# Projection stage of a fused adapter and attention kernel: two low parts of the key weights on VectorE, down and expert products, loads and transpose banks placed anew

### What does this kernel compute?

```python
def adapter(hidden_states, domain_id, ...):          # A = 128, D = 512
    hidden = gelu(einsum('bsd,ad->bsa', hidden_states, down_W) + down_b)
    expert_out = einsum('bsa,boa->bso', hidden, expert_W[idx]) + expert_b[idx][:, None, :]
    hidden = where(valid, expert_out, hidden) + domain_emb[idx][:, None, :]
    x = einsum('bsa,da->bsd', hidden, up_W) + up_b + hidden_states
    return layernorm(x) * ln_gamma + ln_beta

def block(x, gate_score, ...):                       # x: (2, 2048, 512), 16 heads of 32
    h = layernorm(x, gamma1, beta1)
    Q, K, V = h @ Wq + bq, h @ Wk + bk, h @ Wv + bv  # causal attention, softmax
    x1 = x + attention(Q, K, V) @ Wo + bo
    x2 = x1 + gelu(layernorm(x1, gamma2, beta2) @ W1 + b1) @ W2 + b2
    return x + gate_score[:, None, None] * (x2 - x)
```

### What does the change do?

VectorE makes the low parts 2 and 3 of the key weights, and the semaphore waits follow. On GpSimd the other two and the low parts of the third window's input stand at other places. The third and fourth down products stand one key product later, the third before the first transposes of its window and the fourth behind them; the last two expert products stand later too, by one set of transposes and by one key product. ScalarE's and VectorE's steps are placed to match. Gamma and beta are loaded before the second window's transposed input, and the value bias apart from them, behind the key weights; the copy of beta in PSUM is made one row tile later. In the last window the four sets of transposes go to ps_tr and ps_mid in turn, and the last three wait for one evacuation less; in windows 1 and 2 all go to ps_tr as before.

```diff
--- before.py
+++ after.py
@@ -272,6 +272,7 @@
         ids_loaded = sem("ids_loaded")
         small_loaded = sem("small_loaded_a")
         rows_loaded = sem("rows_loaded_a")
+        bv_loaded = sem("bv_loaded")
         up_b_loaded = sem("up_b_loaded")
         down_loaded = sem("down_loaded")
         up_loaded = sem("up_loaded")
@@ -341,7 +342,7 @@
 
         def turned(m, t):
 
-            return ps_tr if m else ps_main[t]
+            return (ps_main[t], ps_tr, ps_tr, (ps_tr, ps_mid)[t % 2])[m]
 
         block = ctx.enter_context(nc.Block())
 
@@ -362,12 +363,13 @@
             sp.dma_start(col[:, :], cols).then_inc(small_loaded, 16)
             sp.dma_start(row[:, R_UP_B, :], rows[:, R_UP_B, :]).then_inc(up_b_loaded, 16)
             load_xn(0)
+            sp.dma_start(row[:, R_LN_G:R_BV, :], rows[:, R_LN_G:R_BV, :]).then_inc(rows_loaded, 16)
             sp.wait_ge(xt_split, 1)
             load_xt(1)
-            sp.dma_start(row[:, R_LN_G:ROWS_A, :], rows[:, R_LN_G:ROWS_A, :]).then_inc(rows_loaded, 16)
             sp.dma_start(w_stage[1], wv.rearrange("(k p) n -> p k n", p=P)).then_inc(w_loaded[1], 16)
             sp.wait_ge(stage_split, 2)
             sp.dma_start(w_stage[0], wk.rearrange("(k p) n -> p k n", p=P)).then_inc(w_loaded[0], 16)
+            sp.dma_start(row[:, R_BV:ROWS_A, :], rows[:, R_BV:ROWS_A, :]).then_inc(bv_loaded, 16)
             load_xn(1)
             sp.wait_ge(xt_split, 2)
             load_xt(2)
@@ -553,22 +555,20 @@
             inverse(0, 2, 1)
             h_lo(0, 1)
             inverse(0, 3, 1)
+            keys_low(0)
             h_lo(0, 2)
-            keys_low(0)
+            keys_low(1)
             h_lo(0, 3)
-            keys_low(1)
             inverse(1, 0, 0)
-            keys_low(2)
+            xt_low(2, 0)
             inverse(1, 1, 0)
-            keys_low(3)
+            xt_low(2, 1)
             inverse(1, 0, 1)
-            xt_low(2, 0)
             inverse(1, 2, 0)
-            xt_low(2, 1)
+            xt_low(2, 2)
             inverse(1, 1, 1)
-            xt_low(2, 2)
+            xt_low(2, 3)
             inverse(1, 3, 0)
-            xt_low(2, 3)
             inverse(1, 2, 1)
             gather_own(0, 0)
             gather_own(0, 1)
@@ -614,10 +614,10 @@
 
         @block.scalar
         def _(act):
-            def xt_high(m):
+            def xt_high(m, halves=(0, 1)):
                 act.wait_ge(xt_loaded, 16 * m)
                 act.wait_ge(down_done, m)
-                for i in range(2):
+                for i in halves:
                     k = slice(i * KD // 2, (i + 1) * KD // 2)
                     nc.scalar.activation(xts[0][:, k, :], xtf[:, k, :], ACT.Copy).then_inc(xt_hi, 1)
 
@@ -698,35 +698,36 @@
             domain_hi(1)
             affine(0, 2)
             normalise(0, 3)
+            xt_high(2, (0,))
             affine(0, 3)
-            xt_high(2)
+            xt_high(2, (1,))
             normalise(1, 0)
+            high((0, "k", 0))
             normalise(1, 1)
-            high((0, "k", 0))
+            high((0, "k", 1))
             gelu(2)
-            high((0, "k", 1))
             affine(1, 0)
             normalise(1, 2)
             high((0, "k", 2))
+            affine(1, 1)
             domain_hi(2)
-            affine(1, 1)
             normalise(1, 3)
+            high((0, "k", 3))
             affine(1, 2)
-            high((0, "k", 3))
 
             xt_high(3)
             affine(1, 3)
             normalise(2, 0)
             normalise(2, 1)
-            gelu(3)
             high((1, "k", 0))
             affine(2, 0)
+            gelu(3)
             normalise(2, 2)
             high((1, "k", 1))
             affine(2, 1)
+            high((1, "k", 2))
             domain_hi(3)
             normalise(2, 3)
-            high((1, "k", 2))
             affine(2, 2)
             high((1, "k", 3))
 
@@ -882,6 +883,11 @@
                     dve.wait_ge(w_loaded[0], 16)
                 nc.vector.tensor_copy(wk_split[0][:, k, :], stage[:, k, :]).then_inc(stage_split, 1)
 
+            def keys_low(k):
+                dve.wait_ge(stage_split, 2 + k + 1)
+                nc.vector.tensor_tensor(wk_split[1][:, k, :], stage[:, k, :], wk_split[0][:, k, :].bitcast(F32),
+                                        ALU.subtract).then_inc(wv_rest_split, 1)
+
             def low(unit):
                 i = turn[unit]
                 n, kind, u = unit
@@ -894,9 +900,11 @@
             def value(unit):
                 n, kind, t = unit
                 dve.wait_ge(main_done, number[unit] + 1)
+                if n == 0 and t == 0:
+                    dve.wait_ge(bv_loaded, 16)
                 if n == 1 and t == 0:
 
-                    dve.wait_ge(w_split, 1 + KD)
+                    dve.wait_ge(w_split, 3)
                 nc.vector.tensor_tensor(v_all[:, n * TT + t, :], ps_main[number[unit] % BANKS][:, :], row[:, R_BV, :],
                                         ALU.add).then_inc(main_free, 1)
 
@@ -950,8 +958,8 @@
             values_low(2)
             norm(0, 2)
             centre(0, 3)
+            values_low(3)
             measure(0, 2, 1)
-            values_low(3)
             norm(0, 3)
             hidden_low(1)
             measure(0, 3, 1)
@@ -959,6 +967,8 @@
                 keys_high(k)
             value((0, "v", 0))
             domain_low(1)
+            keys_low(2)
+            keys_low(3)
             value((0, "v", 1))
 
             residual(1, 0)
@@ -982,10 +992,10 @@
             centre(1, 3)
             measure(1, 2, 1)
             low((0, "k", 0))
-            hidden_low(2)
             norm(1, 3)
             measure(1, 3, 1)
             low((0, "k", 1))
+            hidden_low(2)
             low((0, "k", 2))
             domain_low(2)
             low((0, "k", 3))
@@ -1013,12 +1023,12 @@
             centre(2, 3)
             measure(2, 2, 1)
             norm(2, 3)
-            hidden_low(3)
             low((1, "k", 0))
             measure(2, 3, 1)
             low((1, "k", 1))
+            hidden_low(3)
+            low((1, "k", 2))
             domain_low(3)
-            low((1, "k", 2))
             low((1, "k", 3))
 
             residual(3, 0)
@@ -1099,7 +1109,7 @@
                 for t in range(TT):
                     up_products(t, ps_main[t], False)
                     pe.matmul(ps_main[t][:, :], ident[:, :], xn[0][:, t, :], start=False, stop=True).then_inc(up_done, 1)
-                    if t == 0:
+                    if t == 1:
                         pe.wait_ge(rows_loaded, 16)
                         pe.matmul(ps_beta[:, :], ident[:, :], row[:, R_LN_B, :], start=True, stop=True).then_inc(beta_copied, 1)
 
@@ -1116,7 +1126,7 @@
                 i, bank = TT * m + t, turned(m, t)
                 pe.wait_ge(nrm_done, i + 1)
                 if m:
-                    pe.wait_ge(htf_done, i)
+                    pe.wait_ge(htf_done, i - 1 if m == LAST and t else i)
                 for k in range(KD):
                     last = pe.transpose(bank[:, tile_of(k)], nrm[:, t, k * P:(k + 1) * P], ident[:, :])
                 last.then_inc(tr_done, 1)
@@ -1169,7 +1179,8 @@
                     right = [z[:, :, :] for z in hts[n % 2]]
                     pe.wait_ge(ht_split, TT * n + TT)
                     if n == 0 and u == 0:
-                        pe.wait_ge(w_split, 1 + KD)
+                        pe.wait_ge(w_split, 3)
+                        pe.wait_ge(wv_rest_split, KD + 1)
                 else:
                     left = [z[:, :, u * P:(u + 1) * P] for z in wqs]
                     right = [z[:, :, :] for z in hq]
@@ -1213,12 +1224,12 @@
             main((0, "v", 3))
             up(1, 3)
             main((0, "k", 0))
+            main((0, "k", 1))
             down(2)
-            main((0, "k", 1))
             transposes(1, 0)
             main((0, "k", 2))
+            transposes(1, 1)
             expert(2)
-            transposes(1, 1)
             main((0, "k", 3))
             transposes(1, 2)
 
@@ -1231,13 +1242,13 @@
             main((1, "v", 2))
             up(2, 3)
             main((1, "v", 3))
-            down(3)
             main((1, "k", 0))
             transposes(2, 0)
+            down(3)
             main((1, "k", 1))
             transposes(2, 1)
+            main((1, "k", 2))
             expert(3)
-            main((1, "k", 2))
             transposes(2, 2)
             main((1, "k", 3))
```

### What does the profiler show before the change?

How to read it: one execution, slowest core, us unless ns; L and a number is a source line. 1 busy time by engine, 2 the same in 40 slices (tenths; PEclk the granted TensorE clock), 3 DMA queues, 4 the chain that set the end, 5 groups by cost and what they waited for, 6 DMA issues and landing times. The chain is left out here.

```text
span 489.3 us, 7937 instructions; the slowest of 8 cores (475.5 to 489.3 us)
## 1 busy us (share of the span) xinstructions
PE 441.9 (90%) x2986; PEld 323.6 (66%) x2986; DVE 278.4 (57%) x548; ACT 210.0 (43%) x398; POOL 233.4 (48%) x304
## 2 busy tenths in 40 slices
PE   7688939989988599989999998999999879999996
PEld 6566728868766488644564465457577768888884
DVE  4487943784940079696657655455511657742533
ACT  2347217538293561044336434654662463223210
POOL 1297893866973231045406532580833357646500
PEclk9899979999999989999999997899999999999998
DMA  7992207636058799280357533501201424421003
GB/s 145 271 300 71 84 16 221 114 102 192 34 75 184 201 230 257 82 192 14 66 120 165 117 69 84 131 1 34 78 3 42 157 87 129 85 68 65 0 0 88
DMA packets 35193, 53.51 MB, mean 109 GB/s; under 512 B 3136, under 2 KB 12480, under 8 KB 35152
## 3 DMA queue, kind: packets, MB, share of 16 engines
q1 hardware_dynamic: 35088, 52.91, 43.0%
q0 software_dynamic: 32, 0.07, 0.1%
q10 hardware_dynamic: 34, 0.02, 0.0%
HBM read 40.27 MB, written 12.58 MB: 108 GB/s over the span
## 5 line engine op out<-in xcount | busy, mean ns | idle before, releaser
L1553 ACT ACTIVATE probs<-ps_s 128x512 f32<-128x512 f32 (+9 forms) x172 | 76.5, 511 | 103.8 <-PE ps_s L1691 99.4
L1680 PEld LDWEIGHTS ps_s<-q_stack,k_stack 98*128 98x128 f32 x288 | 47.9, 193 | 26.5 <-ACT probs L1553 20.5
L1680 PE MATMUL ps_s<-q_stack,k_stack 98*128 98x256 f32 (+15 forms) x288 | 64.9, 320 | 0.3 <-ACT probs L1553 0.3
L1588 DVE TENSOR_REDUCE mpart<-ps_m 128x1 f32<-128x512 f32 x72 | 47.6, 688 | 27.2 <-PE ps_m L109 27.0
L109 PE MATMUL ps_m<-k_stack,q_stack 96*128 96x512 f32 x120 | 53.9, 456 | 5.2 <-DMA k_stack<-k_scratch 1.9
L1910 POOL TENSOR_TENSOR w_lo<-w_stage,w_hi 128x512 fp32r<-128x512 f32 x28 | 42.4, 1535 | 30.8 <-ACT w_hi L1935 30.8
L1524 POOL TENSOR_TENSOR pair<-probs 128x480 f32<-128x480 f32 (+3 forms) x48 | 46.7, 1003 | 6.7 <-ACT probs L1553 6.7
L1591 DVE CUSTOM_DVE_ANT_0 junk_b<-ps_m,mask_keys 128x512 bf16<-128x512 f32 x48 | 32.4, 691 | 25.8 <-PE ps_m L109 24.9
L1708 PE MATMUL ps_o<-probs,v_all 128*32 128x256 f32 (+15 forms) x576 | 45.1, 386 | 0.8 <-ACT o_sb L1540 0.8
L1520 POOL COPY pair<-probs 128x128 f32<-128x128 f32 x12 | 3.5, 289 | 78.1 <-ACT probs L1553 52.7
L109 PEld LDWEIGHTS ps_m<-k_stack,q_stack 96*128 96x128 f32 x120 | 23.1, 195 | 24.2 <-DVE mpart L1588 13.1
(11 more groups left out here) (249 smaller groups left out, 1044.1 us busy)
## 6 DMA issues: line engine op xcount, KB each, us to landing
k_stack<-k_scratch SPq DMA_DIRECT2D x48, 256.0 KB, 6.0
k_scratch<-qk_out SPq DMA_DIRECT2D x16, 512.0 KB, 7.3
w_stage<-in_w SPq DMA_DIRECT2D x28, 256.0 KB, 3.2
xn<-in_x SPq DMA_DIRECT2D x4, 1024.0 KB, 12.3
xtf<-in_xt SPq DMA_DIRECT2D x3, 1024.0 KB, 7.8
q_stack<-q_scratch SPq DMA_DIRECT2D x12, 256.0 KB, 7.0
q_scratch<-qk_out SPq DMA_DIRECT2D x4, 512.0 KB, 11.3
xtf<-in_xt SPq DMA_DIRECT2D x4, 256.0 KB, 6.9
```

Of the source, the lines that this page charges most:

```text
L1553: nc.scalar.activation(probs[n % PROBS][:, h:h + together, off:end], scored.rearrange("p (h t) -> p h t", h=together), ACT.Exp, scale=SCAL ...
L1588: nc.vector.tensor_reduce(out, ps[:, :], AX.X, ALU.max).then_inc(unit_free, 1)
L1680: mm = pe.matmul(ps_s[s % SCORE_BANKS][:, at:at + end - off], ks[g % 2][0:MROWS, k // CT, h, k % CT * P:(k % CT + 1) * P], qs[g % 3][0:MRO ...
```

### How long did it take before?

| | |
|---|---|
| median of 3 executions | 486.26 us (486.17 to 488.03) |
| profiled execution, its own time | 491.29 us |
| its span on the slowest core (core 4) | 489.3 us |
| spans of the eight cores | 475.5 to 489.3 us |
| PE busy | 441.9 us, 90% of the span |
| VectorE (DVE) busy | 278.4 us, 57% |
| GpSimd (POOL) busy | 233.4 us, 48% |
| ScalarE (ACT) busy | 210.0 us, 43% |
| DMA | 53.51 MB, mean 109 GB/s |

### Faster or slower?

Change in run time: -2.0%.

The changed kernel took 478.37 us (median of 10 executions), the kernel before 488.12 us beside it on the same chips. The ratio is 0.9802, with a 95% interval of 0.977 to 0.9834: 2% faster. The medians count every execution; the ratio leaves out those in which one die was disturbed.

The account below looks back on a forecast made before the run. TensorE was taken to bound the kernel, held 8.2 us by GpSimd's late low parts; gains of 7.2, 1.8 and 1.2 us, less 1 and 1.2, net 8 us, giving 478.3 us, with 474.5 to 482.5 holding it 8 times in 10.

Parts of the forecast that it names:

- TensorE's wait bounds this stage: Before the third down product: TensorE bounds the kernel here, waiting 8.2 us for GpSimd's low parts of the third window's input.
- all other waits of the first 200 us are short: On TensorE over the first 200 us: its waits are short but for the 8.2 us one.
- 7.2 of the 8.2 us go: Before the third down product: sooner low parts and the second key product remove some 7.2 us of the wait.
- 4 to 5 were estimated: On GpSimd: the last low part of the third window's input comes 4 to 5 us sooner.
- two low parts one place sooner help GpSimd: On GpSimd: its other two key-weight low parts stand one place sooner, part of an input 4 to 5 us sooner.
- 1.8 us come back through the clock: Behind the gap: the clock need not fall, about 1.8 us by the mean of 0.82 over 10 us.
- the first key product's wait of 1.2 us for its weights' low parts goes: At the first key product: its 1.2 us wait for low parts goes too.
- the sooner gamma and beta cost a net 1 us: At the start: a 0.7 us wait goes, but the second window's input and GpSimd's work are delayed, net 1 us lost.
- the two banks and the later expert and fourth down products are worth under 1 us: At the transposes and the later-placed products: the two banks and the expert and later down moves give under 1 us.
- The sum: Whole kernel: 10.2 us of gains, less a net 1 us and some 1.2 us of later waits, net 8 us.
- later waits, forecast at 1.2 us: At work that hangs on layer norms: TensorE arrives sooner, so some 1.2 us come back as waits.

### Why was the prediction right, and what it missed?

**Main cause.** TensorE no longer stands idle for 8.2 us before the third window's down product, and the work behind the wait no longer runs at half clock. With the whole change that wait is 1.6 to 2.2 us in all eight cores. With VectorE's two low parts given back to GpSimd it was 5.4 us, with the down and expert products in their old places 4.4 us, and with only the sooner loads, the banks and steps moved by one place 8.1 us, where the kernel took 0.9958 of the time before (interval 0.9909 to 1.0008). With only loads and banks undone it was 1.6 us, and the kernel took 477.22 us, against 478.37 and 479.24 us of the whole change on other chips. So both moves are needed, and they are the gain. The wait splits between them: from the start of the first key product to the end of GpSimd's last low part of that input it is 11.0 to 11.1 us in the median core of every kernel in which GpSimd makes all four low parts of the key weights, and about 7.2 us where VectorE makes two. That is 3.8 us of the wait, and the second key product ahead of the down product fills 2.8 us. The two kernels that the times compare, without the loads and banks and the whole change, ran on different chips.

**That TensorE's wait bounds this stage** was right: the 8.2 us were on the path, and the first product for the score maxima began at 156.7 and not 167.0 us. That all other waits of the first 200 us are short was misread: core 4 waits 5.4 us before that product, the second longest of its waits, and it counts in the sum below.

```profile
PE ps_tr L109 <- issue: 5.4, 1, 5.4
```

**That 7.2 of the 8.2 us go** was near: 6.0 to 6.6 went. The last low part of the input came 4.2 us sooner in core 4 (65.4 and not 69.7 us) and 5.3 us sooner in the median core, where 4 to 5 were estimated, and the second key product filled 2.8 us. What was left out is that TensorE too comes sooner to this place: the first key product began 1.6 us sooner, so the down product behind it waits that much longer.

**That two low parts one place sooner help GpSimd** did not shorten the wait: with these moves and all four parts still on GpSimd, 8.1 us were left. GpSimd did get ahead, its last low part of the input ending 28.1 us after the first value product and not 30.3. But TensorE got ahead as much, with 17.1 us from the first value product to the first key product and not 19.2. That kernel also had the first half of the input rounded one step sooner, so what GpSimd owes to which move is open. With two parts on VectorE the 28.1 us became 24.3.

**That 1.8 us come back through the clock** was right where the profile of before was taken: the down product took 4.7 us in core 4, with the granted clock at 0.50 (1.2 GHz) for the first 4.0 of them, and 2.9 us at 1.00 (2.4 GHz). With the gap of the kernel before filled with idle products, the down product began 4.1 us later but the first product for the maxima only 2.2, so some 1.9 us came back, while TensorE's waits in between stayed the same (5.5 us, and 5.3 before). It says on the page "TensorE: Matmul & The Clock Gate" of the Trainium skill, section "HAM oscillation — how this bites in real kernels", that idle gaps drop the clock and the next work starts cold; the traces agree, with products every 0.43 us behind the 8.2 us gap and every 0.23 us behind the 2.2 us one.

**That the first key product's wait of 1.2 us for its weights' low parts goes** was right; the row is gone.

**That the sooner gamma and beta cost a net 1 us** was right. The 0.7 us wait for them went, but the second window's input, now queued behind them, took 9.2 us to land in the median core of the whole change and 8.0 with the old loads (11.2 and 7.9 in core 4). GpSimd splits that input ahead of the layer norm's scalars, and TensorE's wait for the first normalised rows rose from 0.9 to 2.3 us in core 4. The first transposes began at 33.1 and 33.3 us in two profiles of the whole change and at 32.0 us with the old loads. The clock has a part in it that the forecast lacked: from 34 to 38 us the granted clock was 0.50 to 0.73 in four of the eight cores with the sooner loads, and 1.00 in all eight with the old ones.

**That the two banks and the later expert and fourth down products are worth under 1 us** was right of the banks: the last window's waits of 0.9 us for an evacuation and 0.5 us for normalised rows became one of 1.6 us for normalised rows. It was too low for the fourth down product: its wait for low parts, 1.4 to 1.5 us in every core before, is gone in all of them. No run put that product or the expert products back alone.

**The sum** was 8 us, and 8.7 us of the median span went, but not by its terms alone. Beyond them came the 1.5 us of the fourth down product and some 1.4 us between the first transposes and the first key product (23.4 and not 26.0 us, of which 1.2 are the wait above); the clock has a part there, at 0.57 to 0.65 from 38 to 42 us in three cores before and in one after. Against them stood later waits, forecast at 1.2 us. The largest is the one before the first product for the maxima, where the kernel waits for the loads of the stacked queries and keys: 0.4 us in the median core before and 2.2 us after. Behind it the granted clock fell in four cores, to 0.66 to 0.83 from 157 to 167 us; in the kernel before it fell so in three, from 167 to 177 us. Of 10.3 us won before that product 9.3 were left where the maxima end and 8.7 at the end; the last 0.6 us was not traced. The predicted 478.3 us meets the measured 478.37 partly by luck: it was reckoned from 486.26 us, and the kernel before measured again had 488.12, so the difference was 9.75 us of medians and not 8, and the terms left out on either side offset each other in part.

### What carries over to other kernels?

When one engine waits long for another, look at both orders: take work off the late engine and put other ready work in front of the wait; here the one gave back 3.8 and the other 2.8 of 8.2 us, and both together 6.5. Count the clock behind the gap as part of its price. A load moved ahead to end a short wait pushes back what is queued behind it; if that feeds an engine whose order puts it before the critical scalars, the start gets later, as here by 1 us. Look as well at the next place where TensorE waits for a load: TensorE came there 10 us sooner, and the wait grew by 1.8 us.

### What was not expected of the hardware?

On one chip the gap had a second price. The kernel before took 496.23 us there, and in 36 of 56 core executions the mean clock was 0.91 to 0.93; in the profile of the change without VectorE's low parts such a core ran at 0.81 from 80 to 230 us and ended 18 us behind another core of the same die with the same gap of 5.4 us. With a gap of 1.6 us, or with the gap filled by idle products, it was 4 of 48 and 4 of 40. These cores always came as a pair of neighbours (0 and 1, 2 and 3, 4 and 5, 6 and 7), so the counts are 18 of 28, 2 of 24 and 2 of 20 pairs. On another chip the kernel before had no core at this mean in 104 core executions, and the kernel with only the sooner loads, the banks and the small moves, with a gap of 8.1 us, had 4 in 80. That the gap raises the odds of such a stretch rests on these counts and on the filled gap; what in the chip decides it, and why the other cores of a die can be spared, stays open.

With the whole change VectorE's two low parts took 3.34 us in core 4, where GpSimd made low parts of its own for most of that time, and 1.28 us in core 6, where it made none meanwhile. The Trainium skill, page "Trainium Architecture — The Big Picture", section "What this means for kernel authors", says that VectorE and GpSimd share a port pair to SBUF under an exclusive lock. The two rows fit that; no run here isolates it.

Core 6's row:

```profile
44.54 1.28 DVE L888 TENSOR_TENSOR wk_lo<-v_all,wk_hi 128x512 fp32r<-128x512 f32 x2
```
